# Issuing two of the message stage's loads from GpSimd's queue between its gathers

**Trace summary.** The page is one execution under the profiler, slowest core; times in us unless marked ns, Lnnn a source line. Parts: engine busy times, 40 slices in busy tenths (PEclk is TensorE's granted clock), DMA queues, the critical chain, the costliest instruction groups (busy, mean ns, idle before and its releaser), DMA issues. The chain is left out here.

```text
span 1853.5 us, 41718 instructions
## 1 busy us (share of the span) xinstructions
PE 1446.5 (78%) x8932; PEld 1083.6 (58%) x8932; DVE 1161.7 (63%) x4078; ACT 930.5 (50%) x2267; POOL 843.2 (45%) x849
## 2 busy tenths in 40 slices
PE   6888525058888888888888599889999999997893
PEld 2222113047667666677676377677777777776892
DVE  6777675447766676767775256666666666666451
ACT  6999900025555555555554245555656656555000
POOL 1001100456666666666661376566666666660000
PEclk9999995569999999999998689999999999999897
DMA  4555590157878887788886298889889989986999
GB/s 130 189 174 177 174 47 9 49 146 228 240 228 233 232 240 223 231 234 233 235 236 161 62 198 211 196 212 211 206 214 212 214 208 207 213 202 155 287 356 262
DMA packets 544771, 364.95 MB, mean 197 GB/s; under 512 B 404767, under 2 KB 505891, under 8 KB 544712
## 3 DMA queue, kind: packets, MB, share of 16 engines
q1 hardware_dynamic: 402678, 243.48, 50.3%
q0 software_dynamic: 28592, 58.30, 13.2%
q10 hardware_dynamic: 113442, 62.54, 12.6%
HBM read 203.90 MB, written 160.21 MB: 196 GB/s over the span
## 5 line engine op out<-in xcount | busy, mean ns | idle before, releaser
L1421 POOL DMA_INDIRECT gotmp<-h_tab,idxmp x400 | 412.8, 1032 | 332.6 <-DMA edge_rows<-gotmp 119.0
L1779 POOL DMA_INDIRECT gotmq<-pqy_tab,shared x395 | 404.9, 1025 | 274.8 <-DMA edge_rows<-gotmq 121.0
L1552 PE MATMUL ps_omp<-w_cat,htmp 97*128 97x288 f32 x784 | 223.6, 430 | 70.3 <-ACT htmp L1605 70.3
L1533 PE MATMUL ps_aggmp<-ermp,hotmp 96*128 96x97 f32 x1568 | 193.5, 278 | 67.2 <-DVE hotmp L1460 67.2
L1533 PEld LDWEIGHTS ps_aggmp<-ermp,hotmp 96*128 96x128 f32 x1568 | 195.9, 196 | 78.1 <-issue 67.4
L1552 PEld LDWEIGHTS ps_omp<-w_cat,htmp 97*128 97x128 f32 x784 | 144.9, 195 | 128.4 <-ACT htmp L1605 51.9
L1929 PE MATMUL ps_qmq<-qmq,hot_tmq 128*128 128x128 f32 x1264 | 183.7, 289 | 42.0 <-ACT hot_tmq L1991 39.1
L1929 PEld LDWEIGHTS ps_qmq<-qmq,hot_tmq 128*128 128x128 f32 x1264 | 153.6, 192 | 103.6 <-ACT hot_tmq L1991 90.7
L376 PE MATMUL ps_e<-x,w_e 4*96 4x500 f32 x200 | 177.6, 1057 | 39.2 <-DMA x<-in_ea_t 38.2
L1611 ACT ACTIVATE mommp<-mommp,eps 128x4 f32<-128x4 f32 x98 | 29.1, 297 | 332.5 <-DVE mommp L1494 328.1
L1845 DVE TENSOR_TENSOR accmq<-accmq,sqmq 128x384 f32<-128x384 f32 x158 | 88.0, 557 | 123.2 <-ACT sqmq L2003 120.5
(11 more groups left out here) (192 smaller groups left out, 2407.2 us busy)
## 6 DMA issues: line engine op xcount, KB each, us to landing
pqy_tab<-pqymp SPq DMA_DIRECT2D x98, 576.0 KB, 3.3
ermq<-edge_rows SPq DMA_DIRECT2D x632, 49.0 KB
ermp<-edge_rows SPq DMA_DIRECT2D x392, 73.5 KB
st_tab<-s_tmq ACTq DMA_DIRECT2D x79, 280.0 KB
s_tfin<-st_tab SPq DMA_DIRECT2D x79, 280.0 KB, 5.5
edge_rows<-gotmp SPq DMA_DIRECT2D x100, 196.0 KB
edge_rows<-gotmq ACTq DMA_DIRECT2D x79, 245.0 KB
qmq<-pqy_tab SPq DMA_DIRECT2D x79, 240.0 KB
```

The lines of the kernel that those rows point to most:

```text
L1421: pool.indirect_dma_start(got[:, u, k, 0:C], None, v.h1_tab[:, :], bass.IndirectOffsetOnAxis(ap=idx[:, u, 0, k:k + 1], axis=0)).then_inc(g ...
L1533: m = pe.matmul(ps_agg[:, u * 512 + w * A1:u * 512 + (w + 1) * A1], hot[:, u, w * SLOTS + r, :], er[:, u, w, r * ROW:r * ROW + A1], start= ...
L1552: m = pe.matmul(ps_o[:, w * 512:w * 512 + 3 * C], ht[:, u, w * P:(w + 1) * P], v.w_cat[:, :], start=True, stop=True)
L1779: pool.indirect_dma_start(got[:, j % R, k, 0:C], None, p_rows[:, :], bass.IndirectOffsetOnAxis(ap=v.src3[:, c:c + 1], axis=0)).then_inc(ga ...
```

**Starting point.**

- median of 3 runs: 1869.28 us (1866.33 to 1876.93)
- profiled execution, its time: 1855.04 us
- its span: 1853.5 us
- its mean granted clock of TensorE: 0.936
- TensorE busy in the whole span: 1446.5 us (78%)
- VectorE, ScalarE, GpSimd busy: 1161.7, 930.5, 843.2 us
- message stage, by the windows: about 1040 to 1720 us

**Task.**

```python
h = jnp.maximum(_layernorm(x), 0.0)
x = x + _L0_gnn_ref(h, src, dst)              # mean of h[src] by dst
h = jnp.maximum(_layernorm(x), 0.0)
# _mlp: relu(h @ W + b), then normalised over all rows (mean, variance), gamma, beta
node_feat = _mlp(h, W_node, b_node, g_node, beta_node)
edge_feat = _mlp(edge_attr, W_edge, b_edge, g_edge, beta_edge)
message = jnp.concatenate([h[row], h[col], edge_feat], axis=1)     # row, col = src, dst
message = _mlp(message, W_msg, b_msg, g_msg, beta_msg)
agg = jax.ops.segment_sum(message, col, num_segments=N)
x = x + agg + node_feat
```

**Patch.**

`load_ea` and the y half of `load_q_y` leave the sync queue. GpSimd issues them: after the five gathers of group j it loads `ea` of group j + 1 and y of group j - 5. GpSimd now waits for `prepared` (VectorE's clearing of buffers) before its first transfer. The sync queue keeps q and the row loads; the sizes and the buffers are the same.

```diff
             @block.sync
-                def load_ea(i, u):
-                    r = u % R
-                    sp_wait(ef_mm, 2 * (number(i, u) - R) + 2)
-                    n = E - (GROUPS - 1) * GE if is_end(i, u) else GE
-                    sp.dma_start(ea[32 * r:32 * r + ED, 0:n], v.ea_t[:, bass.ds(number(i, u) * GE, n)]).then_inc(ea_in[r], 16)
-
-                def load_q_y(i, u):
+                def load_q(i, u):
                     g = number(i, u)
                     sp_wait(q_mm, 2 * (g - 1))
                     sp.dma_start(q[...], v.pqy_tab[...]).then_inc(q_in[u % 2], 16)
-                    sp_wait(y_done, g - 1)
-                    k = NWIN - WP2 * (GROUPS - 1) if is_end(i, u) else WP2
-                    sp.dma_start(y[:, u % 2, 0:k, :], v.pqy_tab[...]).then_inc(y_in[u % 2], 16)
...
                 sp.wait_ge(prepared, 1)
-                load_ea(0, 0)
-                load_ea(0, 1)
-                for u in range(LEAD2):
-                    edge_loads(0, u)
-                    if u == LEAD2 - 2:
-                        load_q_y(0, 0)
-                        load_rows(0, 0)
+                load_q(0, 0)
+                load_rows(0, 0)
                 load_rows(0, 1)

                 def step(i):
                     for u in groups(i):
                         if exists(*at(i, u, 1)):
-                            load_q_y(*at(i, u, 1))
-                        if exists(*at(i, u, LEAD2 - 1)):
-                            edge_loads(*at(i, u, LEAD2))
+                            load_q(*at(i, u, 1))
                         if exists(*at(i, u, 2)):
                             load_rows(*at(i, u, 2))

             @block.gpsimd
+                BEHIND = LEAD2
+
+                def load_ea(j):
+                    r = j % R
+                    wait(pool, ef_mm, 2 * (j - R) + 2)
+                    n = E - (GROUPS - 1) * GE if j == GROUPS - 1 else GE
+                    pool.dma_start(ea[32 * r:32 * r + ED, 0:n], v.ea_t[:, j * GE:j * GE + n]).then_inc(ea_in[r], 16)
+
+                def load_y(g):
+                    wait(pool, y_done, g - 1)
+                    k = NWIN - WP2 * (GROUPS - 1) if g == GROUPS - 1 else WP2
+                    pool.dma_start(y[:, g % 2, 0:k, :], v.pqy_tab[g * GE:g * GE + k * P, 2 * C:3 * C].rearrange("(w p) c -> p w c", p=P)
+                                   ).then_inc(y_in[g % 2], 16)
+
+                pool.wait_ge(prepared, 1)
+                load_ea(0)
                 for j in range(GROUPS):
                     wait(pool, rows_stored[j % R], 16 * (j // R))
                     for k in range(WP2):
                         ...
+                    if j + 1 < GROUPS:
+                        load_ea(j + 1)
+                    if j >= BEHIND:
+                        load_y(j - BEHIND)
+                for g in range(GROUPS - BEHIND, GROUPS):
+                    load_y(g)
```

More of the change, by code:

```diff
@@ L1725, in load_q_y @@
                                  ).then_inc(q_in[u % 2], 16)
-                    sp_wait(y_done, g - 1)
-                    k = NWIN - WP2 * (GROUPS - 1) if is_end(i, u) else WP2
-                    sp.dma_start(y[:, u % 2, 0:k, :], v.pqy_tab[bass.ds(g * GE, k * P), 2 * C:3 * C].rearrange("(w p) c -> p w c", p=P)
-                                 ).then_inc(y_in[u % 2], 16)
                 def load_rows(i, u):
@@ L1746, in load_rows @@
                         sp.dma_start(er[:, r, w, :], v.edge_rows2[bass.ds(first_rows[w], P), :]).then_inc(rows_in[r], 16)
-                def edge_loads(i, u):
-                    if exists(*at(i, u, 2)):
-                        load_ea(*at(i, u, 2))
                 sp.wait_ge(prepared, 1)
-                load_ea(0, 0)
-                load_ea(0, 1)
-                for u in range(LEAD2):
-                    edge_loads(0, u)
-                    if u == LEAD2 - 2:
-                        load_q_y(0, 0)
-                        load_rows(0, 0)
+                load_q(0, 0)
+                load_rows(0, 0)
                 load_rows(0, 1)
```

**After the run.** Change in run time: +2.0%.

The changed kernel took 1909.19 us (median of 4 runs, 1902.15 to 1950.96), the one before 1867.8 us beside it; the ratio is 1.0201, 95% interval 1.0145 to 1.0257. Its profiled execution took 1902.15 us, with a span of 1900.6 us against 1853.5 us. On a second chip the ratio was 1.0224 (1.0146 to 1.0303). The ratios compare undisturbed executions alone, so they can differ from the quotient of two medians, and the one profile of a disturbed execution is that of the kernel with y alone moved. The kernel is slower, by some 38 us by the ratio and 41 us by the medians. Both intervals lie above 1 and contain 1.02, so whether the loss is over or under 2% is not decided.

What follows compares the result with a forecast made beforehand. GpSimd was taken to bound the message stage at 6.4 + 1.3 + 0.8 = 8.5 us a group over the present 8.0; 39 us for 78 groups + 15 us at the start gave +54 us, about 1923 us, range 1885 to 1985.

Steps and rivals of the forecast that it cites:

- The sync queue sets the pace before, and the change takes 1.4 us a group from it: Message stage: the sync queue seems to set the 8.0 us a group; moving both loads takes some 1.4 us from it.
- GpSimd has hardly room, and the two loads fill it: Message stage: GpSimd already needs 6.4 of 8.0 us a group; both loads make it 8.5 us, +0.5 us a group.
- the 0.3 us gap: On GpSimd: a gap of 0.3 us behind each plain load, giving a floor of 1.7 us for the two loads.
- The gathers' term: GpSimd's five gathers at 1.03 us each, with 76.9 us of gaps over 312 gathers: 6.4 us a group.
- The term of the groups: Message stage: 8.5 us a group over the present 8.0, +0.5 us for 78 groups, 39 us.
- y might come too late and add a little: y waits behind the gathers of the fifth group after it and may reach VectorE just too late, adding a little per group.
- The start costs 15 us: Stage start: GpSimd's wait for `prepared`, 7.8 us, and one more group of gathers before the first y, some 7 us.
- The way to the other side: GpSimd issues both loads in under 1 us, TensorE's 7.4 us sets the pace: about 1837 us; faster by over 0.5%: 0.11.
- That +54 us: Whole kernel: the predicted loss, 39 us in the groups + 15 us at the start, about 1923 us.

**Why the prediction was right in outcome and wrong in several terms.**

The main cause of the slower kernel: with the two loads GpSimd has 8.16 us of work in a group (gathers and their gaps 6.65, y 0.94, edge attributes 0.58) where the kernel before passed a group in 8.01 us. GpSimd sets the pace. With y loaded one group earlier it was at work for 501 of 500 us, with no wait, and the kernel was still 1.1% slower; with one of its five gathers left out the same two loads gave 0.8% less time than before; with the edge attributes alone moved, 1.1% less. Over 78 groups the 0.15 us are 12 us, and the full GpSimd also uses up the 20 us that the relieved sync queue gives where GpSimd has room (7.74 to 7.76 us a group). The second cause is the start of the stage, 14.1 us longer, as the gathers start later and the first y stands behind more of them.

- *The sync queue sets the pace before, and the change takes 1.4 us a group from it.* The first half is right. With the edge attributes alone moved, the kernel took 0.9886 (0.9789 to 0.9984) of the time before. The 1.4 us are too small: they add the steps behind q and behind y, while the step behind q stays and the one behind the edge attributes goes. Waits left out, the sync queue worked 8.0 us a group before and 6.0 with the change.
- *GpSimd has hardly room, and the two loads fill it.* Right in mechanism, too large in size. I gave gathers with gaps 6.4, y 1.3 and edge attributes 0.8, 8.5 us in all. Measured are 6.65, 0.94 and 0.58, 8.16. The failed term is the 0.3 us gap that I put behind each plain load: it stands before gathers only. The gathers' term was 0.25 us too small: I spread 76.9 us of gaps over 312 gathers, but only 252 had one, 0.305 us each, and the other 60 stood behind a wait for a buffer and show none. The term of the groups should have read 0.15 x 78 = 12 us, not 39.
- *y might come too late and add a little.* VectorE does wait for y, 95 us in 500. But with y alone moved, in the same place, it still waited (66.5 us in 500) and the kernel was level with the one before (ratio 0.9987). So the waits are not shown to be a cost beside GpSimd's own time; with y one group earlier there were still 85 us of them.
- *The start costs 15 us.* It cost 14.1, but its parts were otherwise: the wait for cleared buffers held the gathers back and the rows came 6.2 us later (I had said 7.8), the first y took 7.8 us more (I had said 7). With the first group's gathers ahead of that wait, 4.6 us of the 6.2 came back.
- *The way to the other side: without a full GpSimd, TensorE's 7.4 us would set the pace.* It is 7.74 to 7.76 us, in two kernels with GpSimd and the sync queue both waiting (the edge attributes alone moved; one gather left out), at 94% of TensorE's time. With the edge attributes alone moved, 7.29 us of the 7.76 are TensorE's busy time and 0.43 us its waits for ScalarE, which the 7.4 us left out. So the whole relief of the sync queue is worth about 0.25 us a group, 20 us, and not 0.6.

That +54 us came as near to the measured +38 to 41 us as it did is partly luck: the term of the groups was 27 us too large, and 12 to 15 us were measured that no term of the prediction names.

What stays open are these 12 to 15 us: 12 + 14 = 26 us are shown. The changed kernel's trace on a second chip fits the 26 us: its groups took 8.16 us each, 12.0 us more in all than in the profile before, its start 14.1 us more, and its span was 28.4 us longer (1881.9 against 1853.5 us). The changed kernel's profile on the first chip has another 20 us in the groups (8.42 us each), where TensorE's granted clock was at its lower level more often (0.96 on average over 500 us, 1.00 before, 0.98 on the second chip). Whether the change brings such stretches or they fell into this execution was not settled. A full GpSimd alone need not bring them: with y loaded one group earlier GpSimd never waited, and the clock stood at 1.00 from 1200 to 1600 us. Nor is it settled why the ratio on the second chip was 1.0224 with so short a trace.

Loading y a group earlier gave 1.0114 (1.0068 to 1.0159) against 1.0201 and 1.0224 for the change, on different chips; the intervals overlap a little. Against the second trace of the change, its start was 3.8 us shorter and its 78 groups 5.6 us (8.09 us each against 8.16); the rest of the difference is not explained.

The Trainium skill, "Perfetto Trace Analysis", section "DMA Optimizations", says that where descriptor generation is the bottleneck, balancing the transfers across the sync, scalar and GpSimd queues may help. The runs here agree with the "may": loads that take GpSimd 0.58 us a group gave 1.1% less time, loads that take it 1.52 us gave 2% more.

**What to carry to other kernels.**

Before moving a transfer to another queue, add up that queue's own time per iteration, gaps included and waits left out, and compare the new sum with the present period; the move pays only as far as the new sum stays below the next limit. Look at how much the relieved queue can give at all: here 0.25 us a group, with TensorE 94% busy by then. Half a move can win where the whole one loses, and a load that is moved behind other work also changes the first iteration, which the average of the loop doesn't show.

**What the runs showed of the hardware.**

- GpSimd's time for a transfer was not in proportion to its number of pieces: 0.94 us for y (640 pieces of 384 bytes), 0.58 us for the edge attributes (4 rows), 1.03 us for a gather of 128 rows, 0.54 us for the setup's store of 128 rows of 3,840 bytes.
- A gap of 0.30 us stood before each gather, also before one that followed a plain load, and none before the plain loads. Where a gather stood behind a wait for a buffer, the profile shows no gap of its own. The Trainium skill, "Perfetto Trace Analysis", section "DMA Instruction — SWDGE (GPSIMD)", says that the recorded end is when the last descriptor is written, not when the data has moved. The records agree: a y load's record ended at 1225.39 us (1224.44 plus 0.95), and VectorE, which waited for its data, began on it at 1228.76 us, 3.4 us later.
- From the stage's start TensorE's granted clock stood at 0.50 (1.2 GHz) up to about 1080 us before, where TensorE was busy for 0.8, 7.0, 9.3 and 8.7 us of the four stretches of 10 us from 1040 us on, and up to about 1100 us with the change. It was at 1.00 (2.4 GHz) from 1090 and 1110 us on; with the change it fell again for a while, to 0.66 on average from 1160 to 1170 us.
